# Two attention stages: row maxima turned on VectorE and sent by DMA; context rows in chunks of 128 neighbouring keys

## What was changed

In context attention the unit "shift" is gone. VectorE reduces the maxima into a 128 x 32 tile and turns it in 32 x 32 blocks; four small DMAs then write them into the rows of `Qst`. The sign moves to the row of ones, now -1. In the last two steps of scores and the one behind them, the weighted values are issued after every chunk and not in twos.

In masked attention a chunk is now 128 neighbouring keys (the last 92), so the exponential reads and writes in order; the load of context rows has one 512 B piece for each key, where before a partition got 12 keys in one piece.

```diff
-    PER_STEP = {"exp": CHUNKS, "V": 3, "K": 3, "shift": 1, "den": 1, "y": 1}
-    PLAN = {0: [("K", 0)], 2: [("K", 1)], 4: [("K", 2), ("shift", 0)], 6: [("V", 0)],
+    PER_STEP = {"exp": CHUNKS, "V": 3, "K": 3, "den": 1, "y": 1}
+    PLAN = {0: [("K", 0)], 2: [("K", 1)], 4: [("K", 2)], 6: [("V", 0)],
...
-        fills = ((self.ones, 1.0), (self.zeros[:], 0.0), (self.one[:], 1.0), (self.own_head[:], 0.0),
+        fills = ((self.ones, -1.0), (self.zeros[:], 0.0), (self.one[:], 1.0), (self.own_head[:], 0.0),
...
         @block.sync
...
+                if has(s, -1, B - 1):
+                    sp.wait_ge(turned_made, s + 2)
+                    wait_pos(sp, e_ready, CHUNKS * s)
+                    rows = Qst[(u + 1) % SLOTS][0:128:64, :, :, :].rearrange("h g j q -> h g (j q)")
+                    for row in range(0, PT, 32):
+                        end = min(row + 32, PT)
+                        sp.dma_start(rows[:, :, row:end], turned[row:row + 8, 0:end - row]).then_inc(shift_made[h], 16)
...
         @block.tensor
...
-            def shift(s, u, i, k):
-                h, unit = u % 2, ("shift", k)
-                pe.wait_ge(top_made, s + 2)
-                if s == -1:
-                    pe.wait_ge(ident_made, 1)
-                units.wait_free(pe, s, h, i, unit)
-                for half in range(2):
-                    for g in range(GROUPS):
-                        mm = nc.tensor.matmul(psE[:, units.slot(h, unit), half, PT * g:PT * (g + 1)],
-                                              top[:, 2 * g + half:2 * g + half + 1].to_broadcast([PT, 128]),
-                                              ident_f16[0:PT, 0:PT], start=True, stop=True)
-                mm.then_inc(ready["shift"], 1)
-
...
                 if c == 0:
-                    units.wait_read(pe, s - 1, i, ("shift", 0))
+                    pe.wait_ge(shift_made[1 - h], 64 * (s // 2 + 1))
...
-                    if c % TAIL == TAIL - 1:
+                    if s >= B - 2:
+                        at = c - TAIL
+                        if at >= 0 and s < B:
+                            weighted_values(s, u, i, at)
+                        if at < 0:
+                            weighted_values(s - 1, (u - 1) % SLOTS, i, at + CHUNKS)
+                    elif c % TAIL == TAIL - 1:
...
         @block.vector
...
-                            tile, third = 2 * (k // 6) + k % 2, k % 6 // 2
+                            tile, third = GROUPS * (k % 2) + k // 6, k % 6 // 2
...
-                    wait_pos(dve, ready["shift"], s + 2)
-                    nc.vector.tensor_reduce(top[:], thirds[:], AX.X, ALU.max).then_inc(top_made, 1)
+                    nc.vector.tensor_reduce(top[0:PT, 0:8], thirds[:], AX.X, ALU.max).then_inc(top_made, 1)
+                    dve.wait_ge(top_made, s + 3)
+                    if has(s, -1, B - 2):
+                        dve.wait_ge(shift_made[h], 32 * (s + 2 + h))
+                    nc.vector.transpose(turned[:], top[:]).then_inc(turned_made, 1)
...
         @block.scalar
...
-            def move_shift(s, u, i, k):
-                h, unit = u % 2, ("shift", k)
-                units.wait_ready(act, s, i, unit)
-                for half in range(2):
-                    row = slice(64 * half, 64 * half + 1)
-                    moved = nc.scalar.activation(Qst[(u + 1) % SLOTS][row, :, :, :],
-                                                 psE[row, units.slot(h, unit), half, 0:BLK].rearrange(
-                                                     "p (g j s) -> p g j s", g=GROUPS, j=2), ACT.Copy, scale=-1.0)
-                moved.then_inc(read["shift"], 1)
...
 # masked attention
-        self.rows = sb("c1_rows", [CHUNK, self.SLOTS, 2, CHUNKS, D])
+        self.rows = sb("c1_rows", [128, self.SLOTS, 2, self.FULL + 1, D])
...
-            keys = self.dram["ctx"][2 * t + b].rearrange("(p c) d -> p c d", c=CHUNKS)
-            for part in (slice(0, self.EVEN), slice(self.EVEN, CHUNK)):
-                eng.dma_start(self.rows[part, u, b, :, :], keys[part]).then_inc(self.rows_loaded[u], 16)
+            keys, to = self.dram["ctx"][2 * t + b], self.rows[:, u, b, :, :]
+            eng.dma_start(to[:, 0:self.FULL, :], keys[0:128 * self.FULL].rearrange("(c p) d -> p c d", p=128)
+                          ).then_inc(self.rows_loaded[u], 16)
+            eng.dma_start(to[0:self.LAST, self.FULL, :], keys[128 * self.FULL:SK]).then_inc(self.rows_loaded[u], 16)
...
-                            mm = nc.tensor.transpose(psT[0:CHUNK, k, (c % 4) * 128:(c % 4 + 1) * 128],
-                                                     weights[:, 1 - h, CHUNK * c:CHUNK * (c + 1)], core.ident[:])
+                            mm = nc.tensor.transpose(psT[0:sizes[c], k, (c % 4) * 128:(c % 4 + 1) * 128],
+                                                     weights[:, 1 - h, 128 * c:128 * c + sizes[c]], core.ident[:])
...
-                        nc.scalar.copy(PTr[:, 4 * k:4 * k + 4, :].rearrange("p c q -> p (c q)"),
-                                       psT[0:CHUNK, k, :]).then_inc(t_moved, 1)
+                        full = min(4, held.FULL - 4 * k)
+                        moved = nc.scalar.copy(PTr[:, 4 * k:4 * k + full, :].rearrange("p c q -> p (c q)"),
+                                               psT[:, k, 0:128 * full])
+                        if full < 4:
+                            moved = nc.scalar.copy(PTr[0:held.LAST, held.FULL, :], psT[0:held.LAST, k, 128 * full:128 * full + 128])
+                        moved.then_inc(t_moved, 1)
...
-                    nc.scalar.activation(weights[:, h, :].rearrange("p (c q) -> p q c", c=CHUNKS),
-                                         P[:, h, :].rearrange("p (q c) -> p q c", c=CHUNKS), ACT.Exp,
-                                         bias=down[:, h:h + 1], scale=scale,
+                    nc.scalar.activation(weights[:, h, :], P[:, h, :], ACT.Exp, bias=down[:, h:h + 1], scale=scale,
                                          accum_out=total[:, h:h + 1]).then_inc(p_made, 1)
```

More of the change, by code:

```diff
@@ L576, in has @@
     def has(kind, s):
-        low, high = {"exp": (0, B), "V": (-1, B - 1), "K": (-3, B - 3), "max": (-2, B - 2), "shift": (-1, B - 1),
+        low, high = {"exp": (0, B), "V": (-1, B - 1), "K": (-3, B - 3), "max": (-2, B - 2),
                      "den": (2, B + 1), "y": (2, B + 1)}[kind]
@@ L585, in count @@
     def count(self, kind, k, s, i):
-        turn = {"exp": s, "V": s + 1, "K": s + 3, "shift": s + 1, "den": i - 1, "y": i - 1}[kind]
+        turn = {"exp": s, "V": s + 1, "K": s + 3, "den": i - 1, "y": i - 1}[kind]
         return self.PER_STEP[kind] * turn + k + 1
@@ L771, in context_attention @@
         thirds = sb("c0_thirds", [PT, 8, 3])
-        top = sb("c0_top", [PT, 8], F16)
-        ident_f16 = sb("c0_ident_f16", [128, 128], F16)
+        top = sb("c0_top", [128, 32], F16)
+        turned = sb("c0_turned", [128, 32], F16)
         sums = sb("c0_sums", [128, HG, 2, S])
@@ L786, in context_attention @@
         den_gathered, rden_made, rden_spread = (sem(f"c0_{n}") for n in ("den_gathered", "rden_made", "rden_spread"))
-        top_made, ident_made = sem("c0_top_made"), sem("c0_ident_made")
+        top_made, turned_made = sem("c0_top_made"), sem("c0_turned_made")
+        shift_made = [sem(f"c0_shift_made{v}") for v in range(2)]
         max_ready, max_read, av_done, o_moved = (sem(f"c0_{n}") for n in ("max_ready", "max_read", "av_done", "o_moved"))
@@ L978, in weighted_values @@
                 mm.then_inc(av_done, 1)
-            make = {"V": values, "K": keys, "shift": shift, "den": denominators, "y": output}
+            make = {"V": values, "K": keys, "den": denominators, "y": output}
             def step(s, u, i):
@@ L1005, in _ @@
             core.wait_small(dve, "c0")
+            nc.vector.memset(top[:], 0.0)
             def queries():
@@ L1064, in _ @@
             core.wait_small(act, "c0")
-            nc.scalar.copy(ident_f16[:], core.ident[:]).then_inc(ident_made, 1)
             act.wait_ge(bo_ready, 1)
@@ L1094, in move_keys @@
                                      ACT.Copy, scale=1.0 / W_SCALE).then_inc(read["K"], 1)
-            def move_shift(s, u, i, k):
-                h, unit = u % 2, ("shift", k)
-                units.wait_ready(act, s, i, unit)
-                for half in range(2):
-                    row = slice(64 * half, 64 * half + 1)
-                    moved = nc.scalar.activation(Qst[(u + 1) % SLOTS][row, :, :, :],
-                                                 psE[row, units.slot(h, unit), half, 0:BLK].rearrange(
-                                                     "p (g j s) -> p g j s", g=GROUPS, j=2), ACT.Copy, scale=-1.0)
-                moved.then_inc(read["shift"], 1)
-            move = {"V": move_values, "K": move_keys, "shift": move_shift}
+            move = {"V": move_values, "K": move_keys}
             def step(s, u, i):
@@ L1395 @@
     SLOTS = 4
-    EVEN = 112
+    FULL = SK // 128
+    LAST = SK - 128 * FULL
```

(7 more changed lines are left out.)

## The computation

```python
# stage 2: context attention, 16 heads of 8
qh = jnp.einsum('bsd,hdk->bhsk', q, W_q)
kh = jnp.einsum('bsd,hdk->bhsk', k, W_k)
vh = jnp.einsum('bsd,hdk->bhsk', v, W_v)
scores = jnp.einsum('bhqk,bhsk->bhqs', qh, kh) * inv_sqrt_dk
attn = jax.nn.softmax(scores, axis=-1)
ctx = jnp.einsum('bhqs,bhsk->bhqk', attn, vh)
...
# stage 5: masked attention, one head of 128
scores = jnp.einsum('nqd,nkd->nqk', Q, Kp) / jnp.sqrt(jnp.float32(DQ))
scores = jnp.where(mask, jnp.float32(-1000000000.0), scores)
w = jax.nn.softmax(scores, axis=2)
y = jnp.einsum('nqk,nkd->nqd', w, V)
```

## Baseline

| what | value |
|---|---|
| median of 3 runs | 1462.32 us (1459.37 to 1465.71) |
| profiled execution: its time, its span | 1463.04 us, 1461.2 us |
| busy share of PE, DVE, ACT, POOL | 84%, 67%, 55%, 35% |
| mean granted TensorE clock | 0.905 |
| exponentials of context attention | 384, mean 919 ns |
| two exponentials in the last step with scores | start at 796.21 and 797.65 us |
| maximum reductions of context attention | 768, mean 674 ns |
| exponentials of masked attention | 16, mean 3095 ns |
| scores of masked attention, first and last start | 1106.5 and 1280.0 us |
| each load of context rows (two for a batch) | 672 KB and 78 KB |

### Its profile

How to read it: one execution, slowest core, us unless ns; L and a number is a source line. 1 busy time by engine, 2 the same in 40 slices (tenths; PEclk the granted TensorE clock), 3 DMA queues, 4 the chain that set the end, 5 groups by cost and what they waited for, 6 DMA issues and landing times. The chain is left out here.

```text
span 1461.2 us, 44628 instructions
## 1 busy us (share of the span) xinstructions
PE 1234.3 (84%) x17559; PEld 870.8 (60%) x17559; DVE 981.4 (67%) x2332; ACT 800.0 (55%) x1312; POOL 512.5 (35%) x546
## 2 busy tenths in 40 slices
PE   5895999999999999999986599978968967661895
PEld 2672466666666666666665367756754644351795
DVE  3786788888888888888870556656754533237796
ACT  1563387777777777787765522233544654442122
POOL 4724666666666667766600300003310000012000
PEclk9896599999999999999998599989987998875898
DMA  5201333323333333223210200009203999811301
GB/s 145 64 0 58 111 113 113 113 95 108 99 95 113 113 113 108 94 91 103 92 35 2 87 1 1 0 10 265 71 17 93 271 237 257 212 65 80 90 2 26
DMA packets 61592, 137.43 MB, mean 94 GB/s; under 512 B 24816, under 2 KB 34400, under 8 KB 60544
## 3 DMA queue, kind: packets, MB, share of 16 engines
q1 hardware_dynamic: 61440, 135.18, 31.6%
HBM read 92.65 MB, written 0.95 MB: 64 GB/s over the span
## 5 line engine op out<-in xcount | busy, mean ns | idle before, releaser
L1034 DVE TENSOR_REDUCE c_thirds<-c_ring 112x1 f32<-112x500 f32 x768 | 484.8, 674 | 110.9 <-PE c_ring L917 108.0
L1114 ACT ACTIVATE c_P<-c_psE 125x896 f32<-125x896 f32 x384 | 349.7, 919 | 121.4 <-PE c_psE L960 119.4
L960 PE MATMUL c_psE<-c_Qst,c_Kst 64*125 64x112 f16 x3072 | 169.3, 230 | 17.0 <-ACT c_P L1114 9.1
L972 PE MATMUL c_psO<-c_P,c_V 125*32 125x168 f32 x3072 | 169.6, 314 | 0.0
L960 PEld LDWEIGHTS c_psE<-c_Qst,c_Kst 64*125 64x125 f16 x3072 | 119.1, 135 | 75.3 <-ACT c_P L1114 46.5
L917 PE MATMUL c_ring<-c_Kst,c_Qst 64*112 64x500 f16 x768 | 158.8, 392 | 5.7 <-DVE c_thirds L1034 2.8
L870 POOL TENSOR_TENSOR c_k_hi<-c_keys_f,c_one 128x500 f16<-128x500 f32 x93 | 95.0, 1022 | 194.6 <-ACT c_keys_f L1093 154.1
L679 POOL TENSOR_TENSOR c_ctx_lo<-c_ctx_f,c_ctx_hi 128x500 f16<-128x500 f32 x96 | 109.3, 1139 | 7.5
L975 PE MATMUL c_psO<-c_P,c_V 125*32 125x56 f32 x3072 | 108.7, 214 | 0.0
L873 POOL TENSOR_TENSOR c_k_lo<-c_keys_f,c_k_hi 128x500 f16<-128x500 f32 x93 | 105.6, 1136 | 7.3
L975 PEld LDWEIGHTS c_psO<-c_P,c_V 125*32 125x32 f32 x3072 | 100.4, 111 | 10.3
(11 more groups left out here) (327 smaller groups left out, 2490.7 us busy)
## 6 DMA issues: line engine op xcount, KB each, us to landing
c_ctx_f<-in_ctxT SPq DMA_DIRECT2D x32, 750.0 KB, 4.3
c_Kst<-c_k_hi SPq DMA_DIRECT2D x64, 375.0 KB
c_ctxT<-in_ctxT SPq DMA_DIRECT2D x32, 750.0 KB, 24.6
c_rows<-in_ctx SPq DMA_DIRECT2D x32, 672.0 KB
c_Kst<-c_k_lo SPq DMA_DIRECT2D x32, 375.0 KB
m_spread<-m_flat SPq DMA_DIRECT2D x8, 392.0 KB, 7.4
c_mask<-in_mask SPq DMA_DIRECT2D x32, 82.0 KB
c_rows<-in_ctx SPq DMA_DIRECT2D x32, 78.0 KB
```

The lines of the kernel that those rows point to most:

```text
L960: mm = nc.tensor.matmul(psE[0:CHUNK, units.slot(h, unit), half, PT * g:PT * (g + 1)], Kst[u][rows, g, CHUNK * c:CHUNK * (c + 1)], Qst[u][r ...
L972: nc.tensor.matmul(psO[R * g:R * g + R, 0:3, 0:S], V3[:, h, c, g, :], P[:, c % P_SLOTS, g, 0:3 * S], start=(c == 0), stop=(c == CHUNKS - 1 ...
L1034: nc.vector.tensor_reduce(thirds[:, tile, third:third + 1], ring[k % Units.RING][0:PT, 0:THIRD], AX.X, ALU.max).then_inc(max_read, 1)
L1114: nc.scalar.activation(P[:, c % P_SLOTS, :, :].rearrange("p g (a n) -> p a g n", a=2), psE[0:CHUNK, units.slot(u % 2, ("exp", c)), :, 0:2 ...
```

## Timing with the edit

The kernel now needs 4.9% less time.

The kernel after takes 1388.89 us (median of 4 runs, 1386.38 to 1393.77) against 1461.27 us before (median of 4, 1459.37 to 1465.71). The ratio is 0.951, with a 95% interval of 0.948 to 0.955: 72 us less, where 21 were forecast. The profiled execution took 1387.35 us, with a span of 1385.5 us and a mean granted clock of 0.921.

A forecast was written before the change was run, and what follows sets the result against it. The prediction took TensorE to bound context attention and DMA to bound masked attention: 1462 - 16.7 (shift unit) - 2 (waits) - 3 (last steps) - 4.5 (exponential) + 5 (short pieces) = 1441 us, range 1424 to 1459 us.

The forecast's parts named there:

- The 21.7 us of context attention: Context attention: forecast gain from removing the shift unit (16.7 us), fewer score-bank waits (2 us) and the last two steps (3 us).
- Masked attention is held by DMA at 255 GB/s.: Masked attention, 1132 to 1242 us: DMA engines fully busy at 255 GB/s, so the loads set its pace.
- 512 B pieces cost a few per cent, 5 us.: Masked attention's context-row loads: shorter pieces slow some 72 us of transfers by a few per cent, 5 us back.
- Half the rate would put the kernel near 1500 us.: Rival, masked attention: 512 B pieces at half rate double 72 us of row transfers; near 1500 us; slower by over 0.5%: 0.07.
- The exponential shows in about three pairs, 4.5 us.: Masked attention: exponential falls from 3.09 to about 1.5 us, showing only in first pairs and the last, 4.5 us off.
- 0.54 us a step for the shift unit, 16.7 us: Context attention, TensorE: removing the shift unit's eight matmuls takes 0.54 us a step off the path, 31 times, 16.7 us.
- 2 us on waits: Context attention: ScalarE loses two copies a step, so fewer waits on a score bank, about 2 us off.
- 3 us at the end: Context attention's last two steps: weighted values issued chunk by chunk even out the exponentials' 1.44 us spacing, 3 us off.

## Review

### Why the prediction was wrong

The prediction, 1441 us with a range of 1424 to 1459, had the direction right and missed 52 us, nearly all of it in masked attention: there it reckoned with no gain (4.5 us off for the exponential, 5 us on for the short pieces), and 48 us came by the medians, 51 by the two traces. The 21.7 us of context attention measured 22.3.

**The main cause of the gain is the load of the context rows going to 128 partitions in place of 112 and 13.** With the rows loaded as before and all else of the change in place (exponential in order), the kernel took 1429.3 us, against 1388.9 for the change: some 40 of the 72 us. With pieces of 6144 B, as long as before, but over all 128 partitions in one DMA it took 1384.5 us; with the one DMA over 112 partitions alone, the other 13 left out, 1413.3 us, although it moved fewer bytes. A packet of 6144 B took 405 ns (median) before, 389 ns over 112 partitions alone, and 234 ns over 128. The stage's rate went from 255 GB/s before to 332 after, and to 397 with long pieces over 128. Part of the 40 us may come by way of TensorE's clock: in the waits for slow loads it fell to 0.50, and six groups of scores took up to 5.3 us in place of 2.7, some 12 us more; with the loads over 128 partitions it stayed at 1.00. How much of these 12 us showed in the time wasn't taken apart.

**"Masked attention is held by DMA at 255 GB/s."** This was the step that failed. It was held by DMA, but I took that rate for what the engines can do, because they showed a full busy share, and so put the change from 112 and 13 to 128 partitions at nothing. Taken alone, with the pieces as long as before, it is worth 45 us (1429.3 to 1384.5). A busy share of 1 here said only that packets were always under way. The trace of before had the refutation: when the first loads ran, one stretch of 2 us showed 414 GB/s, and packets of 6000 B for the context columns took 229 ns then and 373 ns later, beside those of the rows at 405 ns.

**"512 B pieces cost a few per cent, 5 us."** The size was near, the row it came from was not a fit. On 128 partitions short pieces cost 4.4 us against long ones (1388.9 against 1384.5; the intervals overlap), with 332 against 397 GB/s. Under the split they gained 15 us: short pieces over 112 and 13 partitions ran at 281 GB/s with 36 ns a packet, and the kernel took 1414.3 us, against 1429.3 with long ones. Why the split hurts long pieces more is open. The row I judged the pieces by, 274 GB/s between 7 and 8 us, was in the main the load of `x` over 112 partitions in 512 B pieces; its packets took 35 ns at the median, where 512 B packets over 128 partitions take 27 ns. So it already had the slowness of 112 partitions in it.

**"Half the rate would put the kernel near 1500 us."** The rival that I named took the price of the pieces the wrong way for this change; the one missing was that the old load ran at much less than the full rate.

**"The exponential shows in about three pairs, 4.5 us."** It did become 1.55 us from 3.09. Measured, it is 8 us where the loads are slow (1437.1 to 1429.3 us) and 7 us where they are fast (1395.6 to 1388.9), so the size was near but the reason not. Before the change, not three but eight pairs went at the pace of the chain through the engines, 8.4 us each, ahead of the first long wait for a load. In the kernel after, eleven do, at 7.8 us in the mean, and the loads pace the last five. With the strided exponential put back, a pair in the middle takes 8.33 us and not 7.95, since ScalarE had waited 0.88 us for scores that TensorE makes behind the previous pair's products; over ten gaps that is 6.6 us, of which 4.7 come back at the end, where the loads have had more time. That the two totals are 8 and 7 us is thus partly chance, and how the 8 us come about under slow loads was not taken apart.

**"0.54 us a step for the shift unit, 16.7 us; 2 us on waits; 3 us at the end."** The sum of this held. Over 27 steps the period fell by 0.55 us each. The extra 2 us of waits didn't show in these steps. The last two steps with the sums behind them went from 36.2 to 30.0 us. No run takes these 6 us apart; if the last shift unit is put at 0.5 to 1 us of them, the chunk-by-chunk order has the rest, 5 us for 3. At the norm right behind context attention the trace shows 22.3 us gained; with masked attention as before the kernel took 1437.1 us, 25 less than before. The replacement is off the path: 0.21 us for the transpose, and DMAs that land in under 3 us, for which no scores are seen to wait.

Why 112 partitions are slow was not tried further. The rule of the first page for the highest bandwidth, 128 partitions and at least 1 MiB a DMA (section "Rules for kernel authors"), is borne out in its first half by loads of 0.7 to 0.8 MB: 397 GB/s with the load of the rows over 128, 278 with it over 112.

### What to carry to other kernels

A load that keeps all 16 DMA engines busy can still run at two thirds of their rate: compare the time of a packet, by size, between the loads of one kernel and between stretches in which they run alone and together, and look at how many partitions each goes to. Lay a tile out over 128 partitions, even if a tail then needs a load of its own or a few rows are loaded twice; with that, the length of the pieces mattered little here (1384.5 us with 6144 B, 1388.9 with 512 B). And when a transfer is the reference for a forecast, take one that shares every property with the new one, not only the size of its pieces.

### What was unexpected of the hardware

- A load over 112 partitions, which 16 divides too, was slow: there a 6144 B packet took 389 to 405 ns, at 128 it took 234 ns, with the engines' busy share at 1.0 in both. It slowed other loads as well: packets of 6000 B to 128 partitions took 373 ns beside it and 229 ns without.
- On 128 partitions 512 B pieces run at 27 ns each, about 19 GB/s for one engine (512 / 27), where a 6144 B piece has 26 GB/s (6144 / 234). The kernel after moved 332 GB/s in masked attention with half of its bytes in such short pieces; with 6144 B pieces over 128 partitions in their place the rate was 397.
- The strided write of the exponential, 500 B between neighbouring columns, doubled it: 3.09 us against 1.55 us for 1500 columns.
- VectorE turned a 128 x 32 tile of 16-bit numbers in 0.21 us.
